# A three-part layer on one core: expert stream in another order with larger rows, the loop's last low parts earlier, the second attention's values in other banks

### What is the reference?

```
x = x + cross_attention(layernorm(x), ctx)    # 16 heads, 4096 context rows of 128, latent keys and values
x = x + attention(layernorm(x))               # 16 heads, causal, 256 rows; q = [32 plain | 64 rotated], one rotated key for all heads
x = x + experts(layernorm(x))                 # 32 experts, 10 slots each, plus a shared one

# experts
scores = sigmoid(x @ router.T); choose 4 experts a row (3 of 8 groups first)
Xp = x[slots_token]                           # (32, 10, 512)
Y  = (silu(Xp @ W_gate) * (Xp @ W_up)) @ W_down      # W_gate, W_up: 512x256, W_down: 256x512 an expert
out = scatter_add(Y * slot_weight) + shared(x)
```

### What does the change do?

It does the following.

- Stream: blocks 17 to 20 come with their 1 MB of gate and up in one piece, not in quarters; the rest of block 12 is queued before the down parts of blocks 17 to 20, not behind them; blocks 29 to 31 have whole gate and up parts, and their down parts are cut by input chunk (rows of 2 KB), not by output half (rows of 1 KB). Group 7's down products follow the same cut.
- Warming matmuls: three before each quarter of the last group go, those in group 7's down products too; six become eight in group 6's; nine become three between the two transposes ahead of the router; one of two sets in the second attention goes. The router's products for the first 128 rows stand before the transposes of the second.
- End of the loop: in the last pair, at slots 0 and 8, the low products of the slot before stand ahead of the next scores; the very last exponential and low part are cut into halves; the first two heads' transposes stand ahead of the last low products.
- Second attention: the rotated key's last addition moves from VectorE to GpSimd; the copies of the key for the other three buffers come after head 0's plain part; the values go to the psO banks, one tile each after heads 0 and 1, and are waited for by the first product with them.

```diff
-PIECED = 2 * GE
+PIECED = GE
-WARM_START, WARM_HEADS, WARM_TURN, WARM_LAST, WARM_QUARTER, WARM_DOWN, WARM_CHOICE, WARM_ROWS = 14, 3, 4, 9, 3, 6, 3, 4
+WARM_START, WARM_HEADS, WARM_TURN, WARM_LAST, WARM_DOWN, WARM_CHOICE, WARM_ROWS = 14, 3, 4, 3, 8, 3, 4
+def parts_of(todo, s):
+    last = todo is LAST and s == SLOTS - 1
+    return [slice(0, 512), slice(512, 1024)] if last else [slice(0, 1024)]
...
-            for c in range(DC // 2):
-                load_gate_up(RING - 1, c, ld_gu[RING - 1])
-            for g in range(PIECED // GE):
-                for c in range(DC):
...
-                    for k in new(g):
-                        load_gate_up(k, c, ld_gu[k % RING])
-            for g in range(PIECED // GE):
-                sp.wait_ge(y_mm, g + 1)
-                for k in new(g):
-                    load_expert(k, down, ld_down)
-            sp.wait_ge(sh_mm, SH_FREES)
-            for c in range(DC // 2, DC):
-                load_gate_up(RING - 1, c, ld_gu[RING - 1])
-            load_expert(RING - 1, down, ld_down)
...
+            load_expert(RING - 1, slice(0, W_GU // 2), ld_gu)
+            for c in range(DC - 1):
+                sp.wait_ge(gu_part, c + 1)
+                for k in new(0):
+                    load_expert(k, quarters[c], ld_gu)
+            load_group(0, quarters[DC - 1], gu_mm, ld_gu)
+            load_group(1, gate_up, gu_mm, ld_gu)
+            load_group(0, down, y_mm, ld_down)
+            sp.wait_ge(sh_mm, SH_FREES)
+            load_expert(RING - 1, slice(W_GU // 2, W_GU), ld_gu)
+            load_expert(RING - 1, down, ld_down)
+            load_group(1, down, y_mm, ld_down)
...
-            for c in range(DC):
-                for k in range(ENDING, E):
-                    load_gate_up(k, c, ld_end_gu[c])
-            load_group(late, down, y_mm, ld_down)
-            sp.wait_ge(y_mm, late + 2)
-            for n in range(2):
-                for k in range(ENDING, E):
-                    load_down(k, n, ld_end_down[n])
+            load_group(last - 1, gate_up, gu_mm, ld_gu)
+            load_group(last, gate_up, gu_mm, ld_gu)
+            load_group(last - 1, down, y_mm, ld_down)
+            sp.wait_ge(y_mm, last + 1)
+            for c in range(FC):
+                for k in new(last):
+                    part = slice(W_GU + D * c, W_GU + D * (c + 1))
+                    sp.dma_start(ring[k % RING][:, part], a["w_exp"][expert(k)][:, part]).then_inc(ld_end_down[c], 16)
...
+                    turn = todo is LAST and s % HALF == 0
+                    if turn:
+                        context_lo(p - (s == 0), (s - 1) % SLOTS)
                     if s < SLOTS - 1:
                         scores(p, s + 1)
...
+            pe.wait_ge(s_pf, NPAIR * SLOTS - 1)
+            for h in range(2):
+                context_turned(h)
             context_lo(NPAIR - 1, SLOTS - 1)
...
-            def values():
-                for st in range(TT):
-                    mm(psF[st][:, :], ckv[:, P * st:P * st + P], w_vb, start=True, stop=True).then_inc(v_mm, 1)
+            def values(st):
+                if st == 0:
+                    pe.wait_ge(kpe_turned, 2)
+                mm(psO[st][:, :], ckv[:, P * st:P * st + P], w_vb, start=True, stop=True).then_inc(v_mm, 1)
...
                 if h == 0:
+                    pe.wait_ge(kpe_done, 1)
+                elif h == 1:
                     pe.wait_ge(kpe_spread, 1)
-                    pe.wait_ge(v_copied, TT)
...
-            xn_transposes(3)
             for st in range(TT):
+                xn_transposed(3, st)
+                if st == 0:
+                    warm(WARM_LAST, psF[1])
...
-                    if g == NG - 1:
-                        warm(WARM_QUARTER, psF[0])
                     gate_up(g, c)
```

More of the change, by code:

```diff
@@ L113, in gate_up_loaded @@
 def gate_up_loaded(k):
-    pieced = range(RING - 1, RING + PIECED)
-    return 16 * sum(DC if i in pieced else 1 for i in range(k % RING, k + 1, RING))
+    pieces = {RING - 1: 2, **{i: DC for i in range(RING, RING + PIECED)}}
+    return 16 * sum(pieces.get(i, 1) for i in range(k % RING, k + 1, RING))
 def wait(eng, sem, value):
@@ L307, in layer @@
         ld_down = [sem(f"ld_down{i}") for i in range(RING)]
-        ld_end_gu = [sem(f"ld_end_gu{c}") for c in range(DC)]
-        ld_end_down = [sem(f"ld_end_down{n}") for n in range(2)]
+        ld_end_down = [sem(f"ld_end_down{c}") for c in range(FC)]
         gu_part = sem("gu_part")
@@ L437, in load_group @@
                     load_expert(k, part, done)
-            late = (ENDING - RING) // GE - 1
-            for g in range(PIECED // GE, late):
+            quarters = [slice(2 * FI * c, 2 * FI * (c + 1)) for c in range(DC)]
+            sp.wait_ge(sh_mm, 1)
+            load_expert(RING - 1, slice(0, W_GU // 2), ld_gu)
[10 more added lines that the diff above has]
+            load_group(1, down, y_mm, ld_down)
+            last = (E - RING) // GE
+            for g in range(2, last - 1):
                 load_group(g, gate_up, gu_mm, ld_gu)
                 load_group(g, down, y_mm, ld_down)
-            load_group(late, gate_up, gu_mm, ld_gu)
-            sp.wait_ge(gu_mm, late + 2)
-            for c in range(DC):
-                for k in range(ENDING, E):
-                    load_gate_up(k, c, ld_end_gu[c])
-            load_group(late, down, y_mm, ld_down)
-            sp.wait_ge(y_mm, late + 2)
-            for n in range(2):
-                for k in range(ENDING, E):
-                    load_down(k, n, ld_end_down[n])
+            load_group(last - 1, gate_up, gu_mm, ld_gu)
[6 more added lines that the diff above has]
+                    sp.dma_start(ring[k % RING][:, part], a["w_exp"][expert(k)][:, part]).then_inc(ld_end_down[c], 16)
             for n in range(2):
@@ L523, in _ @@
             normalise(H - 1)
+            pool.wait_ge(kpe_turned, 2)
+            kpe = qk[0:PE2, 0, T:2 * T]
+            nc.gpsimd.tensor_tensor(kpe, kpe, rope_b[0:PE2, 1, :], ALU.add).then_inc(kpe_done, 1)
             for h in range(NH2):
@@ L589, in body @@
                     nc.scalar.activation(p_hi[:, s % 2, :], psS[s % 2][:, :], ACT.Exp).then_inc(s_phi, 1)
-                    nc.scalar.activation(p_f[:, s % 2, :], psS[s % 2][:, :], ACT.Exp).then_inc(s_pf, 1)
+                    for part in parts_of(todo, s):
+                        nc.scalar.activation(p_f[:, s % 2, part], psS[s % 2][:, part], ACT.Exp).then_inc(s_pf, 1)
                     for d, c in todo[s][2]:
@@ L630, in nope_part @@
                 nc.scalar.copy(qk[PE2:QW, h % QK_BUFS, :], psA[1][NOPE * (h % 4):NOPE * (h % 4 + 1), :]).then_inc(qk_copied, 1)
-                if h == 0:
-                    for st in range(TT):
-                        act.wait_ge(v_mm, st + 1)
-                        nc.scalar.copy(v2[:, st, :], psF[st][:, :]).then_inc(v_copied, 1)
             def exps(h):
@@ L647, in weights_back, with values_copied @@
                 nc.scalar.copy(pT[:, h % 2, :], turned_bank(h)).then_inc(pT_copied, 1)
-            act.wait_ge(kpe_done, 1)
-            nc.scalar.copy(qk[0:PE2, 1:QK_BUFS, T:2 * T], qk[0:PE2, 0:1, T:2 * T].to_broadcast([PE2, QK_BUFS - 1, T])).then_inc(kpe_spread, 1)
+            def values_copied(st):
+                act.wait_ge(v_mm, st + 1)
+                nc.scalar.copy(v2[:, st, :], psO[st][:, :]).then_inc(v_copied, 1)
             for i in range(NH2 + 3):
@@ L652, in _ @@
                     nope_part(i)
+                if i == 0:
+                    act.wait_ge(kpe_done, 1)
+                    nc.scalar.copy(qk[0:PE2, 1:QK_BUFS, T:2 * T], qk[0:PE2, 0:1, T:2 * T].to_broadcast([PE2, QK_BUFS - 1, T])).then_inc(kpe_spread, 1)
+                if 1 <= i <= TT:
+                    values_copied(i - 1)
                 if i >= 3:
@@ L803, in body @@
                     if s % 2 or todo is LAST:
-                        dve.wait_ge(s_pf, t + 1)
                         wait(dve, s_pv, t - 1)
-                        nc.vector.tensor_tensor(p_lo[:, s % 2, :], p_f[:, s % 2, :], p_hi[:, s % 2, :], ALU.subtract).then_inc(s_plo[s % 2], 1)
+                        for i, part in enumerate(parts_of(todo, s)):
+                            dve.wait_ge(s_pf, t + i + 1)
+                            nc.vector.tensor_tensor(p_lo[:, s % 2, part], p_f[:, s % 2, part], p_hi[:, s % 2, part], ALU.subtract).then_inc(s_plo[s % 2], 1)
                     for d, c in copies:
@@ L851, in _ @@
             kpe = qk[0:PE2, 0, T:2 * T]
[L852 to L855, removed]
+            turn(kpe, psO[0], 1, kpe_turned)
             scale = float(np.float32(1.0) / np.sqrt(np.float32(QW)))
@@ L861, in _ @@
                     wait(dve, q2_done, h - 1)
+                    if h == 1:
+                        dve.wait_ge(kpe_done, 1)
                     turn(qk[0:PE2, h % QK_BUFS, 0:T], psE[h % 2], h % 2, q2_turned)
@@ L993, in xn_transposed @@
                 last.then_inc(ln_tr, 1)
[L995 to L999, removed]
             def rope_transposes(n):
```

(51 more changed lines are left out.)

### What does the profiler show before the change?

One profiled execution on the slowest core, in us unless ns is written; L12 is line 12 of the kernel. 1 busy time (PEld: TensorE's weight loads), 2 busy tenths in 40 slices (PEclk: granted clock), 3 DMA queues, 4 the chain that ended last, 5 costly groups with the idle time before them and its releaser, 6 DMA issues.

```text
span 663.5 us, 15252 instructions
## 1 busy us (share of the span) xinstructions
PE 627.0 (94%) x5998; PEld 463.3 (70%) x6054; DVE 389.3 (59%) x549; ACT 363.0 (55%) x518; POOL 178.1 (27%) x143
## 2 busy tenths in 40 slices
PE   8999899999999999999999999999998999995997
PEld 5876766777777777777777778997556986361443
DVE  5979586767766766766766766553145865300001
ACT  4442765766776776776776777784126874100000
POOL 1260334444443443453453443000001320000000
PEclk9999999999999999999999999999999999997999
DMA  9953874224224224224224224204986043699993
GB/s 351 419 166 79 239 271 96 56 55 98 53 53 95 53 53 95 53 53 95 53 53 95 55 54 105 46 2 192 420 354 255 1 159 128 215 393 414 417 393 101
DMA packets 32152, 105.15 MB, mean 158 GB/s; under 512 B 4592, under 2 KB 9968, under 8 KB 27760
## 3 DMA queue, kind: packets, MB, share of 16 engines
q1 hardware_dynamic: 32112, 104.57, 49.6%
HBM read 77.29 MB, written 0.52 MB: 117 GB/s over the span
## 4 chain that ended last, share of the span: by engine, by line
PE 75%; DVE 9%; issue 6%; ACT 5%; DMA 3%; SPq 1%; POOL 1%; DVEq 0%; ACTq 0%
PE psO L1115 8%; PE psO L1124 8%; PE psO L1116 8%; PE psS L1102 7%; PE psS L1103 7%; PE psM L1074 5%; PE psS L1363 5%; PE psO L1180 4%; DMA arena<-rope 3%; PE psO L1059 3%; DVE arena L768 2%; PE psM L1397 2%; PE psO L1060 2%; PE psO L1307 2%; PE psS L984 1%
## 5 line engine op out<-in xcount | busy, mean ns | idle before, releaser
L768 DVE TENSOR_REDUCE arena<-psM 128x2 f32<-128x1024 f32 x121 | 147.7, 1221 | 66.6 <-PE psM L1074 66.2
L589 ACT ACTIVATE arena<-psS 128x1024 bf16<-128x1024 f32 x128 | 131.3, 1026 | 88.9 <-PE psS L1103 86.8
L484 POOL TENSOR_TENSOR arena<-arena 128x1024 bf16<-128x1024 f32 x56 | 120.8, 2156 | 190.4 <-ACT arena L590 166.9
L1115 PE MATMUL psO<-arena 128*128 128x129 bf16 x1024 | 132.8, 220 | 1.5 <-ACT arena L589 1.2
L1116 PE MATMUL psO<-arena 128*128 128x128 bf16 x1024 | 132.4, 220 | 0.0
L590 ACT ACTIVATE arena<-psS 128x1024 f32<-128x1024 f32 x128 | 130.9, 1023 | 0.0
L1102 PE MATMUL psS<-arena 128*128 128x256 bf16 x512 | 120.5, 273 | 0.9 <-DVE arena L779 0.9
L1103 PE MATMUL psS<-arena 65*128 65x256 bf16 x512 | 120.8, 273 | 0.0
L1115 PEld LDWEIGHTS psO<-arena 128*128 128x128 bf16 x1024 | 99.1, 98 | 20.3 <-issue 12.7
L1116 PEld LDWEIGHTS psO<-arena 128*128 128x128 bf16 x1024 | 99.4, 97 | 6.7
L806 DVE TENSOR_TENSOR arena<-arena 128x1024 bf16<-128x1024 f32 x72 | 88.6, 1233 | 14.6 <-ACT arena L590 14.6
(11 more groups left out here) (197 smaller groups left out, 739.2 us busy)
## 6 DMA issues: line engine op xcount, KB each, us to landing
arena<-arena SPq DMA_DIRECT2D x96, 256.0 KB, 3.7
arena<-w_exp SPq DMA_DIRECT2D x20, 1024.0 KB, 16.0
arena<-w_exp SPq DMA_DIRECT2D x29, 512.0 KB, 13.4
arena<-w_exp SPq DMA_DIRECT2D x54, 256.0 KB, 8.1
arena<-w_pair SPq DMA_DIRECT2D x8, 1088.0 KB, 19.2
arena<-w_o SPq DMA_DIRECT2D x1, 4096.0 KB, 20.3
arena<-ctx SPq DMA_DIRECT2D x4, 512.0 KB, 12.8
arena<-rope SPq DMA_DIRECT2D x4, 512.0 KB, 14.1
```

The costliest lines, as they stand in the source:

```text
L484: nc.gpsimd.tensor_tensor(p_lo[:, s % 2, :], p_f[:, s % 2, :], p_hi[:, s % 2, :], ALU.subtract).then_inc(s_plo[0], 1)
L589: nc.scalar.activation(p_hi[:, s % 2, :], psS[s % 2][:, :], ACT.Exp).then_inc(s_phi, 1)
L768: nc.vector.reduce_max(maxes[:, :, st, c], maxima_bank(q, m)[:, :].rearrange("p (j n) -> p j n", j=2), AX.X).then_inc(s_mfree, 1)
L1115: mm(psC[:, st, :], ph, vx[:, GROUP * g + i, 0:CW], start=g == 0 and i == 0 and st == 0, stop=False, skip_group_check=True)
```

### How fast was the old version?

| what | value |
|---|---|
| time, median of 3 | 666.23 us |
| the profiled execution: its time, its span | 665.71 us, 663.5 us |
| busy share: PE, DVE, ACT, POOL | 94%, 59%, 55%, 27% |
| issues of expert weights: 256 KB, 512 KB, 1024 KB | 54, 29, 20 |
| moved from 560 to 664 us | 32.07 MB |
| one exponential of the float32 copy (L590), one low part on VectorE (L806) | 1023 ns, 1233 ns |
| granted clock, mean of the span | 0.995 |

### What happened to the run time?

Change in run time: -1.4%.

| | before | after |
|---|---|---|
| median | 667.3 us (4 runs) | 658.21 us (4 runs, 656.09 to 659.68) |
| ratio of the two, 95% interval | | 0.986 (0.9836 to 0.9884): 9.3 us less |
| profiled execution: time, span | 665.71, 663.5 us | 657.64, 655.8 us |
| issues of expert weights of 256, 512, 1024 KB | 54, 29, 20 | 22, 31, 27 |
| granted clock, mean of the span | 0.995 | 0.991 |

What follows compares the result with a forecast made beforehand. The DMA stream, full from about 575 to 650 us, was taken to bound the experts' stage. Gains of 1.7 (rate) + 5 (behind the stream's end) + 2.9 (ahead of the experts) = 9.6 us gave 656.6 us, range 652.5 to 662.5.

Steps and rivals of the forecast that it cites:

- The earlier block 12 takes 5.8 + 2.7 us out of TensorE's path, and yet isn't the gain: Experts, group 3: most of a 5.82 us load wait and 2.7 us of slow-clock work leave TensorE's path; stream ends no sooner.
- The stream ends 1.7 us sooner by larger rows: Experts' weight stream: 8 MB change from 2 KB rows at 387 GB/s to larger rows at 421, about 1.7 us.
- Behind the stream's end 6 us go, less 1 us of new waits for whole 1 MB pieces: 5 us net: Kernel's end, after about 650 us: of 13.5 us, 6 go, less perhaps 1 us of new waits; 5 us in the sum.
- a tail of 5.3 us: Kernel's end, from 658.24 us on: last sums, additions and store take 5.3 us and remain.
- 1 to 1.5 us of down products: After the stream's end: half of the last down products remains, with TensorE waiting for the stream; 1 to 1.5 us.
- The new waits: Experts' stream: TensorE waits for whole 1 MB pieces, which takes perhaps 1 us off the 6 us gained at the end.
- The front gives 2.9 us: Ahead of the experts: second attention's entry 1.4 us, halved last exponential and low part about 1, router's earlier products 0.5.
- The halved last exponential and low part: End of the loop, ahead of the experts: halving these gives about 1 us.
- The second attention's entry: Path to its first scores: key's spread (0.83 us) and value copies (1.08 us) leave, less a slower GpSimd addition: 1.4 us.
- The router's products moved forward: Router, ahead of the experts: its earlier products give 0.5 us.
- The strongest way to the other side, TensorE idle and then slow at the end: TensorE idles before groups 6 and 7; low clock in last group and tail returns about 10 us: 667 us; no separate chance.

### Why was the prediction right in the total, and which terms were mis-sized?

The main cause of the measured outcome is that 24 matmuls without a use left TensorE's path at the end of the kernel. Taken alone out of the kernel before, they make it 5.5 us faster (ratio 0.9918, interval 0.9889 to 0.9946; 5.2 us in the trace, from the experts' first product to the end), and put back into the changed kernel they cost 5.0 us in the trace, of the 9.3 us of the whole change. The closer order ahead of the experts adds 1.9 us when it is done alone (ratio 0.9972, interval 0.9947 to 0.9998), and the new order, rows and cut of the stream the rest, 0.4 us by the traces and 1.9 by the ratios; which of the two is open.

The forecast was 656.6 us, between 652.5 and 662.5; 658.21 were measured. By the gain it is 9.6 us forecast and 9.3 measured; the rest of the difference is the time of the kernel before, 666.23 us when the forecast was made and 667.3 with a fourth execution. Point by point:

- *The earlier block 12 takes 5.8 + 2.7 us out of TensorE's path, and yet isn't the gain.* Right, and the step most worth testing. With only the order of the queue undone, so that the rest of block 12 came behind the down parts again, group 3 was 8.9 us late again, but the end of the kernel, counted from the first expert product, only 1.2 us; TensorE, if it comes early to group 3, stands still for 4.9 us before group 6 instead and gets 0.59 of the clock after it.
- *The stream ends 1.7 us sooner by larger rows.* Right in kind, and probably too large: with the small rows put back, the rate was 386 to 388 GB/s where it is 410 to 424, and the trace showed 1.1 us more from the first expert product to the end, where traces of the same code differ by 0.5 us.
- *Behind the stream's end 6 us go, less 1 us of new waits for whole 1 MB pieces: 5 us net.* Right in size: 13.5 us became 8.8, so 4.7 went. The terms don't quite make the sum: a tail of 5.3 us and 1 to 1.5 us of down products leave 6.7 to 7.2 of the 13.5, not 6. The new waits don't show: before groups 6 and 7 TensorE waited 4.88 and 0.48 us for whole pieces, and 4.38 and 1.72 us when the changed pieces came in quarters again. The reason given for the rest was partly wrong. The forecast had TensorE waiting for the stream to its end, with half a group's down products left. In fact TensorE waits for a load for the last time until 644.15 us. Behind this wait stand eight warming matmuls (1.67 us, seven of them in the profile) and group 6's down products (1.86 us); the stream ends meanwhile, at about 647 us, and the whole of group 7's down products come after it. What left was the warming, and the forecast didn't see that those eight stay in the path.
- *The front gives 2.9 us.* It gave 2.1 in the profiled execution. The halved last exponential and low part: 1.0 forecast, 1.1 measured, together with the first two heads' transposes that moved ahead of the last low products (from the low products ahead of the last scores to the first projection it took 7.30 us, now 6.21). Not in the sum was the place of the low products ahead of the scores, at slots 0 and 8 of the last pair: at both, 5.32 us from one set of low products to the next became 4.56, 1.5 us together. With a start that was 0.1 us later, these make the 2.5 us at the first projection. The second attention's entry: 1.4 forecast, 1.0 measured. The router's products moved forward: 0.5 forecast, nothing measured, because ScalarE loads a table between its last copy and the activation that uses those products, and they run beside it; from the copy's end to that activation it took 1.3 us before and after. The lines of the kernel after's timeline that show it, ScalarE first:

```profile
556.62 0.59 ACT L541 COPY arena<-psS 128x512 f32<-128x512 f32 x1 [1.50 <-PE psS L990]
557.22 1.28 ACT L679 ACT_TABLE_LOAD   x1
558.52 0.22 ACT L679 ACTIVATE arena<-psM 128x64 f32<-128x64 f32 x1
```

```profile
557.26 1.08 PE L1304 MATMUL psM<-arena 128*128 128x32 f32 x8 [0.67 <-ACT arena L541]
```

  The products take 1.08 us, the table load 1.28. "ScalarE: Activation LUTs" of the Trainium skill (section "What ACT_TABLE_LOAD costs") puts the load at about 1283 ns; the 1.28 us here agree.
- *The strongest way to the other side, TensorE idle and then slow at the end.* It came about in part: the clock fell before group 6, whose gate and up took 5.61 us instead of 3.4, but it was back for group 7 and the tail. A fall that was not forecast took place ahead of the experts instead: every trace of a kernel with the closer front and its reduced warming showed one stretch at half clock there. In the profiled execution it cost about 1.3 us: from the first scores of the second attention to its output products took 43.43 us, and 42.12 in the trace with block 12 behind again, where the clock held.

That the gain came out within 0.3 us, and the time within 1.6, is thus partly luck: the front lost 1.3 us to the clock and won 1.5 us that weren't counted, the end went for a reason that was only half seen, and what the new stream gave is known no better than 0.4 to 1.9 us, where the forecast has 1.7.

### What carries over to other kernels?

A wait that disappears in mid-stream is worth only what reaches the end: with a queue that is full to its last byte, ask first what stands behind the last load, and count that. Matmuls that keep the clock up are work like any other once the wait that they filled is gone: look in the chain of waits whether they stand behind the last semaphore, and price them there against the half clock that they prevent. When a kernel's runs scatter by some microseconds, look at the granted clock of each stage in several traces before its parts are compared, and compare stages, not ends.

### What did the runs show of the hardware that was not expected?

- The clock can fall where TensorE hardly stands still. In the kernel after it fell within 541 to 543 us, in a row of matmuls whose idle gaps were 0.2 us, and it was 0.50 until about 545; the same matmuls ran at 1.00 in the kernel before. Two further traces with the reduced warming (the front alone, the warming at the end put back) had the fall there too; two others (block 12 behind again, small rows) had it from between 557 and 558 us on, for about 3.4 and 6.8 us, with gaps of 0.5 and 0.7 us before it. The granted clock of a stretch is either one of two levels or a mixture of them, 0.50 and 1.00; "TensorE: Matmul & The Clock Gate" of the Trainium skill (section "Part 1: The HAM clock gate") says the same of its events, 4/8 and 8/8, 1.2 and 2.4 GHz. With the warming ahead of the experts back in the changed kernel, the one trace showed no fall; why it came in one place or the other is open.
- Rows of 1 KB in pieces of 256 KB ran at 352 GB/s (the last down parts before, 647 to 649 us), rows of 2 KB in pieces of the same size at 389 (the last down parts in the kernel with the small rows; 394 to 399 in the kernel after, 643 to 646 us), and rows of 8 KB in pieces of 1 MB at 410 to 424. "DMA: Bandwidth & Descriptors" of the Trainium skill (section "Specifications") names 512 B as the least transfer for line rate; here rows of two and four times that length were still 17% and 6 to 8% slower than the fastest stretch with the longest (352 and 389 to 399 against 424). The first two have pieces of the same size; the third has larger pieces as well, so there row and piece are not told apart.
